# A small vision transformer block: which queue loads the weights and patches of chunk 0, and in what order

## The chip, the cores and the metric

One core of one Trainium2 chip runs the kernel. The metric is device time in microseconds (us) for one execution, the median of several runs. Engines are called PE (TensorE; PEld is its weight load), DVE (VectorE), ACT (ScalarE), POOL (GpSimd) and SP (SyncE). SP and ACT issue the DMAs of this kernel, each on a queue of its own; SPq and ACTq in a row mean the issuing instruction.

## The reference, cut to what matters

32 images of 3x96x96 become 36 patches each, are projected to 256 numbers per patch, get a class token and a position, and pass through one attention and one feed-forward block with post-layer-norms. All is float32.

```python
tokens = einsum('bnd,ed->bne', patchify(x), W) + b        # 36 patches of 768 numbers, 256 outputs
h = concatenate([cls, tokens], axis=1) + pos_embedding     # 37 tokens per image
h = layernorm(h + attention(h, Wp, bp, Wv, Wo))            # causal; scores from sigmoid(h @ Wp + bp)
h = layernorm(h + ffn(h, gamma, beta, fc1_q, fc1_scales, fc1_bias, fc2_q, fc2_scales, fc2_bias))
```

## The kernel before

The host lays the patches out as `in_patches`: 4 chunks of 8 images, 3 colour channels `c`, 128 partitions, 2 halves `ih`, 288 patches. The patch weights `in_tok_W` have the same contraction split: 3 channels, 128 partitions, 2 halves, 256 outputs. A channel of patches is 288 KB (128 rows of 2304 B), a channel of weights 256 KB (128 rows of 2048 B). For channel 0 both are loaded in two halves (144 KB and 128 KB, rows of 1152 B and 1024 B); the other channels come whole.

PE works in a fixed order, each step behind its own semaphores. `keep_busy` multiplies the identity 12 times, `turn_weights_of_subsets` is one tiny matmul, then chunk 0 is projected: `first_products` (channel 0; waits for `w0_in[ih]` and `x0_in[ih]`), `more_products(1)` and `more_products(2)` (each waits for `w_in[c]` and `x_in[0][c]`). After that PE takes the first three of six steps of chunk 1 (`project(1, 0)`, waits for `x_in[1][c]`), then `values_and_signs(0)`, which waits for the tokens of chunk 0 (`hT_ready`, written by DVE), the class tokens, `wvp_in` (the 296 KB of value and path weights) and `bias_step` 7, and then the rest of chunk 1. From there on the program alternates attention on tiles of 3 images, the projections of chunks 2 and 3, and the feed-forward of 10 token blocks, all written out by hand.

The small vectors are: `columns_sb` (45 KB, rows of 360 B: biases, class token, positions), which DVE needs for `posb` (L707, L708) and the class tokens; three copies of `bp` (0.2 KB each) into `bias_f`, which POOL zeroes first (`bias_step` 1, L259) and then splits in five instructions (L295 to L303); and `b2` (the feed-forward bias of 1 KB read 128 times, 128 KB), which POOL needs only for the first carry.

SP issues, without a wait, the patches of chunk 0 and 1, `wvp`, the patches of chunks 2 and 3, `wo`, and the feed-forward weights and scales (four arrays of 1 MB). ACT issues the two halves of `wT` channel 0, the columns, `wT` channels 1 and 2, loads its Exp table, and issues `bias_f` three times and `b2`. ACT's first computation is `signs_of(0)` (L625).

Of the kernel before, what the change touches and what calls it, by code (L numbers as in the profile page):

```python
# [6 lines left out]
ACT = mybir.ActivationFunctionType  # L7
# [8 lines left out]
def vit_block(nc, patches_in, tok_in, columns_in, wvp_in_rows, bp, wo_in_rows, fc1_q, fc1_scales, fc2_q, fc2_scales,  # L16
              fc2_bias, out):

    B, T, D = out.shape
    NP = T - 1  # L20
    CHUNKS, C, _, KC, CP = patches_in.shape
    KT = C * KC
    E2 = D // 128
# [43 lines left out]
    def rows(t):  # L67
        return images(t) * T

    def there(t):  # L70
        return 0 <= t < TILES

    def width(b):
        return 128 if b else FIRST
# [4 lines left out]
    def tokens_of(b):  # L79
        return slice(first_token(b), first_token(b) + width(b))  # L80

    def in_pair(b):
        at = width(b - 1) if b % 2 else 0
        return slice(at, at + width(b))

    def pair_width(p):
        return width(2 * p) + width(2 * p + 1)

    with ExitStack() as ctx:
        def sb(name, shape, dt=F32):  # L90
            return ctx.enter_context(nc.sbuf_tensor(name, shape, dt))
# [4 lines left out]
        def sem(name):  # L96
            return ctx.enter_context(nc.semaphore(name))
# [21 lines left out]
        wT = sb("wT", [128, C, KC, D])  # L119
# [52 lines left out]
        w0_in = [sem(f"w0_in{i}") for i in range(KC)]  # L172
        x0_in = [sem(f"x0_in{i}") for i in range(KC)]
        w_in = [sem(f"w_in{i}") for i in range(C)]
# [35 lines left out]
        def by_group(ap, n):  # L210
            return ap.rearrange("p (g n) -> p g n", g=HG)[:, :, 0:n]
# [4 lines left out]
        def hidden_block(p, j):  # L216
            return bank_s[:, j, :].rearrange("p (i n) -> p i n", i=2)[:, :, 0:pair_width(p)]
# [6 lines left out]
        @block.sync  # L224
        def _(sp):
            def patch_block(chunk, c):
                sp.dma_start(xT[:, chunk, c], patches_in[chunk, c]).then_inc(x_in[chunk][c], 16)

            for ih in range(KC):
                sp.dma_start(xT[:, 0, 0, ih], patches_in[0, 0, :, ih]).then_inc(x0_in[ih], 16)  # L230
            patch_block(0, 1)
            patch_block(0, 2)
            for c in range(C):
                patch_block(1, c)
            sp.dma_start(wvp[:], wvp_in_rows).then_inc(wvp_in, 16)
            for chunk in (2, 3):
                for c in range(C):
                    patch_block(chunk, c)
            sp.dma_start(wo[:], wo_in_rows).then_inc(wo_in, 16)
            sp.dma_start(q1[:], fc1_q).then_inc(q1_in, 16)  # L240
            sp.dma_start(s1[:].rearrange("p g n -> p (g n)"),
                         fc1_scales.rearrange("(o g) n -> o (g n)", o=1).broadcast_to([128, G1 * F])).then_inc(s1_in, 16)
            sp.dma_start(q2[:], fc2_q).then_inc(q2_in, 16)
            sp.dma_start(s2[:].rearrange("p g n -> p (g n)"),
                         fc2_scales.rearrange("(o g) n -> o (g n)", o=1).broadcast_to([128, G2 * D])).then_inc(s2_in, 16)
            for b in range(OUTS):
                sp.wait_ge(fin_ready, b + 1)
                sp.dma_start(out_flat[tokens_of(b), :], fin[b % 2][0:width(b), :]).then_inc(stored[b % 2], 16)
            sp.wait_ge(stored[0], 16 * ((OUTS + 1) // 2))
            sp.wait_ge(stored[1], 16 * (OUTS // 2))  # L250
# [352 lines left out]

        @block.scalar
        def _(act):
            for ih in range(KC):
                act.dma_start(wT[:, 0, ih], tok_in[0, :, ih]).then_inc(w0_in[ih], 16)
            act.dma_start(columns_sb[:], columns_in).then_inc(columns_in_sem, 16)
            for c in range(1, C):
                act.dma_start(wT[:, c], tok_in[c]).then_inc(w_in[c], 16)  # L610
            act.preload_act_table(ACT.Exp)

            act.wait_ge(bias_step, 1)
            for part in range(PARTS):
                act.dma_start(bias_f[32 * part:32 * part + 1], bp.rearrange("(o n) -> o n", o=1)).then_inc(bias_in, 16)
            act.dma_start(b2[:], fc2_bias.rearrange("(o n) -> o n", o=1).broadcast_to([128, D])).then_inc(b2_in, 16)

            def signs_of(t):
                n = rows(t)
                act.wait_ge(proj_psum, t + 1)  # L620
                if t > 0:
                    act.wait_ge(phi_ready, t)
                else:
                    act.wait_ge(consts, 1)
                act.activation(signs[0:n, :, FIRST_SIGN:FIRST_SIGN + DEPTH],  # L625
                               bank_p[0:n, D:D + HD].rearrange("p (h d) -> p h d", d=DEPTH), ACT.Tanh,
                               scale=0.5).then_inc(signs_ready, 1)

            def values_of(t):
                n = rows(t)  # L630
                if t > 1:
                    act.wait_ge(ctx_psum, t - 1)
                act.activation(values[t % 2][0:n, :], bank_p[0:n, 0:D], ACT.Copy).then_inc(values_ready, 1)

            def phi_columns(t):
                n = rows(t)
                act.wait_ge(phi_psum, t + 1)
                if t > 0:
                    act.wait_ge(score_psum, t)
                act.activation(phi_q[:, :, 0:n], by_group(bank_p[:, 0:HG * R], n), ACT.Copy)  # L640
                act.activation(phi_k[:, :, 0:n], by_group(bank_p[:, 0:HG * R], n), ACT.Copy,
                               scale=weight_col[:, 0:1]).then_inc(phi_copied, 1)

            def exponentials(t):
                n = rows(t)
                act.wait_ge(score_psum, t + 1)
                if t > 0:
                    act.wait_ge(ctx_psum, t)
                scores = bank_s[0:n, :, 0:HG * R].rearrange("p i (g q) -> p i g q", g=HG)
                act.activation(probs[0:n, :, :, 0:n], scores[:, :, :, 0:n], ACT.Exp, scale=1.0 / DEPTH).then_inc(exp_ready, 1)  # L650

            def silu_of(p, j):
                act.wait_ge(y_psum, 4 * p + j + 1)
                if p > 0:
                    act.wait_ge(z_psum, 4 * p)
                for i in range(2):
                    f = 2 * j + i
                    last = act.activation(act2[:, f, 0:pair_width(p)], hidden_block(p, j)[:, i], ACT.Silu,  # L658
                                          bias=b1_col[:, f:f + 1])
                last.then_inc(act_ready, 1)  # L660

            def normed_columns(b):
                w = width(b)
                act.wait_ge(n2T_psum, b + 1)
                if b > 3:
                    act.wait_ge(y_psum, 4 * (b // 2 - 1))
                for e in range(E2):
                    last = act.activation(hnT[b // 2 % 2][:, e, in_pair(b)], bank_o[:, e * 128:e * 128 + w], ACT.Identity,  # L668
                                          scale=gamma_col[:, e:e + 1], bias=beta_col[:, e:e + 1])
                last.then_inc(hnT_ready, 1)  # L670

            act.wait_ge(columns_in_sem, 16)
            act.wait_ge(weight_ready, 1)
            signs_of(0)
            values_of(0)
            for a in range(LAST):
                phi_columns(a)
                if a == FIRST_Z_AT + 1:
                    act.wait_ge(z_psum, 2)
                    act.activation(z_parts[:], bank_z[:, 0:D], ACT.Copy).then_inc(z_parts_ready, 1)  # L680
                if a - 1 in HIDDEN_AT:
                    act.preload_act_table(ACT.Exp)
                exponentials(a)
                if there(a + 1):
                    signs_of(a + 1)
                    values_of(a + 1)
                if a in TURN_AT:
                    normed_columns(TURN_AT[a])
                if a in HIDDEN_AT:
                    act.preload_act_table(ACT.Silu)  # L690
                    for j in range(4):
                        silu_of(HIDDEN_AT[a], j)
            for b in (OUTS - 2, OUTS - 1):
                normed_columns(b)
            for j in range(4):
                silu_of(OUTS // 2 - 1, j)
# [218 lines left out]
```

## Time and profile before

| | |
|---|---|
| median of 3 runs (lowest, highest) | 148.2 us (148.1, 148.22) |
| span of the profiled execution | 147.2 us |
| PE busy | 138.4 us, 94% |
| DVE, ACT, POOL busy | 72.9, 56.1, 47.1 us |
| granted PE clock, mean | 0.991 of full speed |
| DMA | 10.64 MB, nearly all in the first 26 us |

The span runs from the first to the last instruction of one profiled execution; it is the only time recorded for that execution, and 1.0 us shorter than the median of the runs. Rates in the profile are in GB/s, that is thousands of bytes per us, while sizes of DMAs are in KB of 1024 bytes. A DMA "lands" when the last of its DMA engines has reported.

### The profile page before, as it was taken

To read this page: it belongs to the slowest core of one execution; us is meant where nothing else is said; L and a number is where in the kernel's file an instruction comes from. 1 tells how busy PE (TensorE), PEld (TensorE's weight loads), DVE (VectorE), ACT (ScalarE), POOL (GpSimd) and SP (SyncE) were. 2 spreads that over 40 slices of the span, in tenths; PEclk is the share of its full clock that TensorE was granted. 3 is DMA by queue.
4 is the path that set the end of the run, shared out by engine and by line. 5 is a ranking of instruction groups with operands and counts; after the bars stand their busy time and mean duration, and the time that the engine had idled before them with its cause. 6 is when DMAs were issued, how large, how long until landed. Compare 5 with 4: busy or idle time off the path is not lost.

```text
span 147.2 us, 2700 instructions
## 1 busy us (share of the span) xinstructions
PE 138.4 (94%) x1028; PEld 109.4 (74%) x1028; DVE 72.9 (50%) x146; ACT 56.1 (38%) x124; POOL 47.1 (32%) x125
## 2 busy tenths in 40 slices
PE   6849999999999999999999999999999999999970
PEld 6537777757768956788787778877888878788850
DVE  2022215847779567792275968128775047430141
ACT  1200141504256656465682356567055422235000
POOL 6021104217037045562083255118352023720022
PEclk9999999999999999999999999999999999999996
DMA  4999999200000000001000100100010100110011
GB/s 141 283 305 394 424 427 427 120 0 4 0 0 2 4 4 0 13 1 36 0 0 4 36 0 4 36 0 0 0 40 0 36 0 0 40 36 0 0 38 36
DMA packets 4962, 10.64 MB, mean 72 GB/s; under 512 B 694, under 2 KB 2518, under 8 KB 4438
## 3 DMA queue, kind: packets, MB, share of 16 engines
q1 hardware_dynamic: 4080, 9.51, 17.1%
q10 hardware_dynamic: 870, 0.96, 2.4%
q8 instruction: 8, 0.13, 0.4%
q14 instruction: 4, 0.03, 0.1%
HBM read 9.26 MB, written 1.21 MB: 71 GB/s over the span
## 4 chain that ended last, share of the span: by engine, by line
PE 87%; DMA 5%; DVE 3%; ACTq 1%; POOL 1%; issue 1%; POOLq 0%
PE bank_s L504 22%; PE bank_z L536 19%; PE bank_z L404 10%; DMA wT<-in_tok_W 5%; PE bank_p L419 4%; PE bank_s L441 4%; PE bank_w L456 3%; PE bank_p L420 3%; PE bank_o L475 3%; PE bank_o L476 3%; PE bank_w L460 3%; PE bank_w L536 2%; PE bank_o L482 2%; PE bank_w L404 2%; PE bank_p L429 2%; DVE w L797 2%
## 5 line engine op out<-in xcount | busy, mean ns | idle before, releaser
L504 PE MATMUL bank_s<-hnT,w 128*128 128x256 f32 (+1 forms) x160 | 32.9, 364 | 0.0
L504 PEld LDWEIGHTS bank_s<-hnT,w 128*128 128x128 f32 x160 | 28.7, 190 | 3.8 <-ACT hnT L668 0.4
L536 PE MATMUL bank_z<-w,act 128*128 128x256 f32 x128 | 30.0, 381 | 0.0
L536 PEld LDWEIGHTS bank_z<-w,act 128*128 128x128 f32 x128 | 23.5, 190 | 3.0
L658 ACT ACTIVATE act<-bank_s,columns_sb 128x256 f32<-128x256 f32 (+1 forms) x40 | 16.1, 454 | 18.5 <-PE bank_s L504 18.5
L322 POOL TENSOR_TENSOR rstd<-var,exponents 128x3 f32<-128x3 f32 (+1 forms) x10 | 8.7, 870 | 37.6 <-DVE var L757 37.4
L744 DVE RECIPROCAL recip<-bank_w 128x222 f32<-128x222 f32 (+1 forms) x11 | 16.4, 1495 | 1.0 <-PE bank_w L460 1.0
L404 PE MATMUL bank_z<-xT,wT 128*128 128x288 f32 x60 | 16.4, 415 | 0.0
L640 ACT ACTIVATE phi_q<-bank_p 128x222 f32<-128x222 f32 (+1 forms) x11 | 3.9, 351 | 27.4 <-PE bank_p L429 27.4
L751 DVE BATCH_NORM_STATS2 stats<-bank_o 128x6 f32<-128x256 f32 (+1 forms) x10 | 4.3, 431 | 17.8 <-PE bank_o L476 17.7
L404 PEld LDWEIGHTS bank_z<-xT,wT 128*128 128x128 f32 x60 | 10.9, 190 | 3.0
L650 ACT ACTIVATE probs<-bank_s 111x888 f32<-111x888 f32 (+1 forms) x11 | 9.8, 888 | 6.7 <-PE bank_s L441 6.6
L739 DVE TENSOR_TENSOR probs<-probs,allowed 111x888 f32<-111x888 f32 (+1 forms) x11 | 11.6, 1053 | 1.4 <-ACT probs L650 1.4
L668 ACT ACTIVATE hnT<-bank_o,columns_sb 128x128 f32<-128x128 f32 (+1 forms) x20 | 7.9, 452 | 11.1 <-PE bank_o L482 11.1
L340 POOL TENSOR_TENSOR fvar<-fmv,quarter_eps 128x1 f32<-128x1 f32 (+1 forms) x10 | 1.9, 188 | 27.9 <-DVE fmv L785 27.9
L766 DVE TENSOR_SCALAR n<-bank_o,mv,rstd 128x256 f32<-128x256 f32 (+1 forms) x10 | 5.4, 542 | 8.6 <-POOL rstd L322 8.6
L311 POOL TENSOR_TENSOR signs<-signs 111x8 f32<-111x8 f32 (+1 forms) x11 | 4.3, 389 | 16.8 <-ACT signs L625 16.8
L777 DVE SCALAR_TENSOR_TENSOR res<-bank_z,carry 128x256 f32<-128x256 f32 x8 | 3.4, 421 | 12.0 <-PE bank_z L536 10.6
L419 PE MATMUL bank_p<-wvp,hT 128*111 128x296 f32 (+1 forms) x22 | 8.1, 452 | 0.0
L335 POOL TENSOR_TENSOR carry<-carry,b_quarter 128x256 f32<-128x256 f32 (+1 forms) x10 | 7.2, 722 | 0.8
L792 DVE TENSOR_SCALAR fin<-res,fmv,frstd 128x256 f32<-128x256 f32 (+1 forms) x10 | 4.1, 411 | 6.7 <-POOL frstd L342 6.6
L625 ACT ACTIVATE signs<-bank_p 111x40 f32<-111x40 f32 (+1 forms) x11 | 2.2, 203 | 13.5 <-PE bank_p L421 13.5
(102 smaller groups left out, 195.7 us busy)
## 6 DMA issues: line engine op xcount, KB each, us to landing
xT<-in_patches SPq DMA_DIRECT2D x11, 288.0 KB, 8.6
q<-in_fc_q SPq DMA_DIRECT2D x2, 1024.0 KB, 12.4
s<-in_fc_scales SPq DMA_DIRECT2D x2, 1024.0 KB, 14.3
out<-fin SPq DMA_DIRECT2D x9, 128.0 KB, 1.7
wT<-in_tok_W ACTq DMA_DIRECT2D x2, 256.0 KB, 7.6
wvp<-in_wvp SPq DMA_DIRECT2D x1, 296.0 KB, 9.5
xT<-in_patches SPq DMA_DIRECT2D x2, 144.0 KB, 2.8
wT<-in_tok_W ACTq DMA_DIRECT2D x2, 128.0 KB, 3.0
```

The source lines that it names most:

```text
L322: pool.tensor_tensor(rstd3[0:w, :], var3[0:w, :], exponents[0:w, :], ALU.pow).then_inc(rstd3_ready, 1)
L335: pool.tensor_tensor(carry[b % 4][0:w, :], carry[b % 4][0:w, :], b2_quarter[0:w, :], ALU.add).then_inc(carry_step, 1)
L404: last = mm(token_bank(chunk, e)[:, 0:CP], wT[:, c, ih, e * 128:(e + 1) * 128], xT[:, chunk, c, ih], start=(k == 0), stop=(k == KT - 1))
L419: mm(bank_p[0:n, 0:D + HD], hT[:, 0, columns(t)], wvp[:, 0, :], start=True, stop=False)
L441: last = mm(bank_s[0:n, i, g * R:g * R + n], phi_k[32 * i:32 * (i + 1), g, 0:n], phi_q[32 * i:32 * (i + 1), g, 0:n], start=True, stop=True)
L504: last = mm(block[:, i], w1[:, e, f * 128:(f + 1) * 128], hnT[p % 2][:, e, 0:n], start=(e == 0), stop=(e == E2 - 1))
L536: last = mm(z_bank(b)[0:w, 0:D], act2[:, f, in_pair(b)], w2[:, f, :], start=(f == 0), stop=(f == FB - 1))
L650: act.activation(probs[0:n, :, :, 0:n], scores[:, :, :, 0:n], ACT.Exp, scale=1.0 / DEPTH).then_inc(exp_ready, 1)
L658: last = act.activation(act2[:, f, 0:pair_width(p)], hidden_block(p, j)[:, i], ACT.Silu, bias=b1_col[:, f:f + 1])
L668: last = act.activation(hnT[b // 2 % 2][:, e, in_pair(b)], bank_o[:, e * 128:e * 128 + w], ACT.Identity, scale=gamma_col[:, e:e + 1], bias ...
L739: tt(by_head, by_head, keep.broadcast_to([n, H, n]), ALU.mult).then_inc(probs_ready, 1)
L744: dve.reciprocal(recip[:, :, 0:n], by_group(bank_w[:, HG * R:2 * HG * R], n)).then_inc(recip_ready, 1)
```

## The change

The weights of chunk 0 move from ACT's queue to SP's and stand there in turn with the patches: half 0 of weights and patches, half 1 of both, then channel 1 of both, channel 2 of both. ACT's queue keeps the columns (now first), the three `bias_f` copies and `b2`, all ahead of the table load. No transfer changes its size or shape, and no computation changes.

```diff
             for ih in range(KC):
+                sp.dma_start(wT[:, 0, ih], tok_in[0, :, ih]).then_inc(w0_in[ih], 16)
                 sp.dma_start(xT[:, 0, 0, ih], patches_in[0, 0, :, ih]).then_inc(x0_in[ih], 16)
-            patch_block(0, 1)
-            patch_block(0, 2)
+            for c in range(1, C):
+                sp.dma_start(wT[:, c], tok_in[c]).then_inc(w_in[c], 16)
+                patch_block(0, c)
             for c in range(C):
                 patch_block(1, c)
...
         def _(act):
-            for ih in range(KC):
-                act.dma_start(wT[:, 0, ih], tok_in[0, :, ih]).then_inc(w0_in[ih], 16)
             act.dma_start(columns_sb[:], columns_in).then_inc(columns_in_sem, 16)
-            for c in range(1, C):
-                act.dma_start(wT[:, c], tok_in[c]).then_inc(w_in[c], 16)
-            act.preload_act_table(ACT.Exp)
-
             act.wait_ge(bias_step, 1)
             for part in range(PARTS):
                 act.dma_start(bias_f[32 * part:32 * part + 1], bp.rearrange("(o n) -> o n", o=1)).then_inc(bias_in, 16)
             act.dma_start(b2[:], fc2_bias.rearrange("(o n) -> o n", o=1).broadcast_to([128, D])).then_inc(b2_in, 16)
+            act.preload_act_table(ACT.Exp)
```

## Rows read from the trace of the kernel before

**Rows 1.** The page's chain that ended last, by engine.
```profile
PE 87%; DMA 5%; DVE 3%; ACTq 1%; POOL 1%; issue 1%; POOLq 0%
```

**Rows 2.** The chain in order of time, first 16 us: start, length (us), what.
```profile
2.19 7.09 DMA wT<-in_tok_W
9.27 0.04 issue
9.32 1.24 PE bank_p L392 x4
10.56 0.97 PE bank_o L392 x4
...
14.92 0.50 PE bank_p L419 x2
```

**Rows 3.** Waits of the span: us in total, times, longest.
```profile
POOL bias_parts L295 <- DMA bias_f<-in_bp: 6.8, 1, 6.8
DVE posb L707 <- DMA columns_sb<-in_columns: 3.3, 1, 3.3
PE bank_p L392 <- DMA wT<-in_tok_W: 2.6, 1, 2.6
```

**Rows 4.** Timeline, first 16 us: start, length (us), engine, line, what.
```profile
0.79 0.89 ACTq L607 DMA_DIRECT2D wT<-in_tok_W  x2
0.79 0.86 SPq L230 DMA_DIRECT2D xT<-in_patches  x2
0.93 0.13 POOL L259 MEMSET bias_f<- 96x40 f32 x1
1.70 2.33 SPq L227 DMA_DIRECT2D xT<-in_patches  x5
4.07 1.48 SPq L235 DMA_DIRECT2D wvp<-in_wvp  x1
4.30 0.36 ACTq L616 DMA_DIRECT2D b<-in_fc_bias  x1
4.38 0.41 PEld L384 LDWEIGHTS bank_p<-xT,wT 128*128 128x128 f32 x2
14.52 0.42 PEld L419 LDWEIGHTS bank_p<-wvp,hT 128*111 128x111 f32 x2
```

**Rows 5.** DMA issues, one by one: KB, us from issue to landing.
```profile
wT<-in_tok_W ACTq DMA_DIRECT2D x1, 128.0 KB, 3.1
xT<-in_patches SPq DMA_DIRECT2D x1, 288.0 KB, 6.1
xT<-in_patches SPq DMA_DIRECT2D x1, 288.0 KB, 7.0
wT<-in_tok_W ACTq DMA_DIRECT2D x1, 256.0 KB, 8.0
wvp<-in_wvp SPq DMA_DIRECT2D x1, 296.0 KB, 9.5
b<-in_fc_bias ACTq DMA_DIRECT2D x1, 128.0 KB, 8.0
```

**Rows 6.** Windows: stretch and length, busy us of each engine, PEclk, DMA share, GB/s.
```profile
0.00:4.00 4.00, 2.56 (x12) 2.42 (x12) 0.96 (x4) 0.84 (x1) 2.26 (x25) 1.00 0.52 157
4.00:6.00 2.00, 2.00 (x9) 1.53 (x8) 0.16 (x1) 0.44 (x1) 0.00 (x0) 1.00 0.81 214
6.00:9.00 3.00, 0.70 (x3) 0.19 (x2) 0.81 (x6) 0.00 (x0) 0.00 (x0) 1.00 1.03 373
9.00:11.00 2.00, 1.68 (x7) 1.37 (x8) 0.00 (x0) 0.00 (x0) 0.89 (x4) 1.00 1.01 244
11.00:13.00 2.00, 2.00 (x10) 1.58 (x9) 0.46 (x1) 0.00 (x0) 0.55 (x2) 1.00 1.01 383
13.00:26.00 13.00, 13.00 (x80) 9.58 (x83) 3.86 (x7) 2.93 (x9) 2.08 (x7) 1.00 1.03 425
```

**Rows 7.** DMA queues from 9 to 11 us (q1 is SP's, q10 ACT's).
```profile
q1 hardware_dynamic: 180, 0.37, 51.2%
q10 hardware_dynamic: 126, 0.12, 49.6%
```

## The prediction

> **What bounds the kernel now.** I read the chain that ended last first: PE is 87% of it and DMA 5% [rows 1]. In order of time, the DMA part is one piece at the start: the second 256 KB of patch weights, channel 1, are issued by ACT at 2.19 us and land 7.09 us later, at 9.28; `more_products(1)` (L392) starts at 9.32 [rows 2]. The list of waits gives the price: PE idles 2.6 us there and for no other DMA; two other DMA waits, of POOL and DVE, are longer but lie off the chain [rows 3]. After 9.32 PE runs without a gap worth naming, so a microsecond won or lost at this gate is one won or lost at the end, as long as no later gate takes over. The next gate that could is `values_and_signs(0)`: PE loads its first weights at 14.52 [rows 4], and `wvp`, issued at 4.07 and 9.5 us on its way, lands at 13.57 [rows 4, 5]. That is 0.95 us of slack. The question is therefore only when the last of weights and patches of channel 1 lands in the new order.
>
> **How bytes turn into landings.** The queues must be weighed by bytes moved. The windows [rows 6] give, summed, 0.63 MB moved by 4 us, 1.06 by 6, 2.18 by 9, 2.66 by 11 and 3.43 by 13. When both queues have work they move about the same number of packets, one packet a row of an array, whatever its size; from 9 to 11 us it was 180 on SP's queue and 126 on ACT's [rows 7]. With even turns, weights channel 1 are complete after 512 packets of each queue: ACT's 256 KB of weights, 45 of columns, 256 of weights; SP's 288 KB of channel 0 and twice 288 KB. That is 1421 KB = 1.455 MB, moved at 6 + 0.40/0.373 = 7.1 us. It landed at 9.28, 2.2 us later. The same reckoning for other arrays: channel 2 of the patches (issued at 1.70 + 0.47 = 2.17, five issues in 2.33 us) comes to the same 7.1 and landed at 8.3, lag 1.2; the next patch block (issued at 2.64, 7.0 us under way) is at 2.01 MB, 8.6 us, landed 9.6, lag 1.1; `wvp` with all before it is 2965 KB = 3.04 MB, 12.0 us, landed 13.6, lag 1.6; weights channel 2 (issued at about 2.67) 8.6 us, landed 10.7, lag 2.1; `b2` with everything due before it 2.44 MB, 10.1 us, landed 12.3, lag 2.2 [rows 4, 5, 6]. So arrays on SP's queue landed 1.1 to 1.6 us after the bytes say so, on ACT's 2.1 to 2.2.
>
> **The change part by part.** *Removed:* the two later patch blocks that stood ahead of or beside channel 1's weights. Ahead of the gate now stand both halves of channel 0 (256 + 288 KB) and channel 1 of both arrays (256 + 288), on one queue: 1088 KB. *Beside it:* ACT's queue now holds the columns from 0.79, the three copies of `bias_f`, which wait only for a memset that ends at 1.06 [rows 4], and `b2`, which so is issued near 2.3 to 2.5 instead of 4.30 (columns 0.45 us, three small issues of about 0.35). It has 128 packets and takes turns with SP's while those of weights and patches pass; all of it goes ahead of the gate. That makes 1261 KB = 1.291 MB against 1.455 before, and by the old curve 6 + 0.23/0.373 = 6.6 us. But `b2` is dear: the stretch from 9 to 11 us, when it was the work of ACT's queue, moved 244 GB/s where the stretch ahead moved 373 and the one behind 383, and its packets, a third of the bytes of SP's, took as much engine time in total (49.6% for 126 against 51.2% for 180) [rows 6, 7]. 2 x 129 = 0.26 MB were not moved, 0.69 us at 373. This loss comes to lie ahead of the gate: 7.3 us. The bounds of this term are 0 (the slow stretch had another cause) and 0.9.
>
> The dip from 4 to 6 us (214 GB/s) [rows 6] falls where the columns' 128 small packets pass and is in the old curve already; the columns now pass at the start instead, beside channel 0's halves. These landed 3.1 us after issue at the latest, near 4.3 [rows 4, 5], and `first_products` starts at 4.38 and is done before 7, so a delay of channel 0 by up to some 2 us hides in the wait for channel 1.
>
> *Issue.* SP needs about 0.43 us per issue (two in 0.86, five in 2.33) [rows 4]. Patches of channel 1 are the sixth, so issued from 0.79 + 5 x 0.44 = 3.0 us to 3.4, against the 7.3 us at which their bytes would have passed: hidden. The halves come at 0.44 us each instead of in pairs, which can leave the DMA engines short at the start; I take 0.1 us for it, between 0 and 0.4. The eighth issue on SP took 1.48 us [rows 4], as if the queue were full; the eighth is now patches of channel 2, and a delay of 1 us there leaves its bytes still behind others. The gate is then 7.4 plus a lag. SP's lags were 1.1 to 1.6; I take 1.3, the middle: 8.7 us, and PE starts at 8.75 instead of 9.32, 0.57 us earlier. With ACT's lag of 2.2 it would be 9.6.
>
> The Trainium skill ("DMA: Bandwidth & Descriptors", section "Issuing engines are not separate DMA queues") says that DMAs of all issuing engines run on the same 16 DMA engines and interleave, and that issuing from several engines saves only sequencer time. By that alone the move to one queue buys no bandwidth and costs issue time; what is left of the gain is order.
>
> *What comes behind.* Channel 2 of both arrays is 544 KB more, 0.557/0.373 = 1.5 us behind the gate, while `more_products(1)` lasts 1.24 + 0.97 - 0.25 = 1.95 [rows 2]: hidden. Each block of chunk 1 follows 0.8 us apart, ahead of PE. `wvp` has the same bytes ahead of it as before, so lands near 13.6; PE now wants it at 14.52 - 0.57 = 13.95. Covered, by 0.35. The bias chain and `posb` come earlier and cost nothing, having been covered before. The table load stands now behind ACT's issues, which are through near 3 us; ACT computes first near 16. PE's clock was 1.00 in every stretch to 13 us [rows 6] with an idle of 2.6 us; a shorter one gives no reason for a fall.
>
> **Sum.** 147.2 - 0.57 = 146.6 of span; the runs stand 1.0 above it: 148.2 - 0.6 = 147.6 us.
>
> **The rivals.** *A, the forecast:* the order saves 0.3 to 0.9 us. For it: the bytes. Against: everything turns on the lag. 147.6; chance 0.45.
> *B, `wvp` becomes the gate:* if `b2` isn't dear, the new gate is 6.7 + 1.2 = 7.9 us and would save 1.4, but PE then waits for `wvp`, which caps the gain at 0.95 (more, if `wvp` is itself some tenths earlier). For it: the two scale arrays, also one row or two read for all partitions, are among what moves at 425 GB/s from 13 to 26 us [rows 6]. Against: the dip while `b2` passes [rows 7]. 147.2; chance 0.15.
> *C, no difference:* fewer bytes ahead of the gate, but `b2` and a lag of 1.7 to 2.0, since the last of two arrays must now land: gate 9.1 to 9.4. 148.2 within 0.3; chance 0.22.
> *D, slower:* the lag isn't the queue's but that of a DMA engine that fell behind in the slow stretches, and it is 2.2 or more for whichever array closes the gate; `b2` and the columns now put both slow stretches ahead of it. 7.4 + 2.2 = 9.6, and 9.9 with the higher bounds of issue: PE starts 0.3 to 0.6 later, 148.5 to 148.8. It decides from the point where patches of channel 1 land after 9.28. For it: 2.1 to 2.2 was seen three times; against: SP's arrays never had it. Chance 0.18.
>
> **How the numbers follow.** About 0.2% (0.3 us) is what a measurement of this kernel can tell from no change. Faster: A and B, 0.60; same: C, 0.22; slower: D, 0.18. The range leaves out a tenth on each side: from B with an early `wvp` (147.0) to the near end of D (148.5). The forecast's own range is 147.3 to 147.9.
>
> **What the profile would show.** Right: the wait of L392 ends near 8.7 on `xT` or `wT` with 2.0 us of idle; `b2` lands before patches of channel 1; the rate dips while `b2` passes, between 3.5 and 6.5 us; `wvp` lands near 13.6, before PE wants it; all behind is shifted as a block. Wrong: an idle of PE ahead of L419 (B), a landing of channel 1 after 9.28 (D), a first product later than 6 us, or a PE gap that wasn't there behind 15 us.

## The result: 1.4% slower, and the profile after

| | before | changed |
|---|---|---|
| median of 4 runs (lowest, highest) | 148.16 us (148.1, 148.22) | 150.51 us (148.95, 151.04) |
| ratio, 95% interval | | 1.0137 (1.0101 to 1.0173) |
| span of the profiled execution | 147.2 us | 148.8 us, of a run of 150.72 us |

I had forecast 147.6 us. A ratio leaves out executions over 1.5% above the fastest of the same kernel, so where it is called a lower bound below, the slowest are not in it. The four runs of the changed kernel fall apart by the granted clock: 150.72, 150.31 and 151.04 us had spans of 148.8, 148.3 and 149.0 at a mean clock of 0.986 to 0.989; 148.95 us had a span of 147.1 at 0.998.

The chain of the changed kernel in order of time (start, length in us, what) answers to [rows 2]:

```profile
3.13 5.98 DMA xT<-in_patches
9.10 0.14 issue
9.24 2.13 PE bank_p L394 x4
11.37 1.74 PE bank_o L394 x4
13.11 0.97 PE bank_p L394 x4
14.08 0.97 PE bank_o L394 x4
...
16.50 0.50 PE bank_p L421 x2
```

The gate is now the patches of channel 1, landed at 9.10, and PE starts behind it at 9.24: 0.08 us earlier than in the execution shown of before. But the first eight matmuls then take 2.13 + 1.74 = 3.87 us where they took 1.24 + 0.97 = 2.21 [rows 2]. The windows (stretch, length, busy us of PE, PEld, DVE, ACT, POOL, then granted clock, DMA share, GB/s) say why:

```profile
4.00:6.00 2.00, 2.00 (x7) 1.35 (x5) 1.01 (x7) 0.03 (x1) 1.38 (x6) 1.00 0.76 147
...
9.00:10.00 1.00, 0.76 (x2) 0.65 (x3) 0.00 (x0) 0.00 (x0) 0.00 (x0) 0.69 1.04 409
10.00:11.00 1.00, 1.00 (x3) 0.72 (x3) 0.00 (x0) 0.00 (x0) 0.00 (x0) 0.50 1.04 409
11.00:12.00 1.00, 1.00 (x3) 0.69 (x3) 0.00 (x0) 0.00 (x0) 0.00 (x0) 0.50 1.04 410
12.00:13.00 1.00, 1.00 (x4) 0.69 (x3) 0.00 (x0) 0.00 (x0) 0.00 (x0) 0.60 1.05 410
```

The third figure from the end is the clock: 0.50 (1.2 instead of 2.4 GHz) from 10 to 12 us, where it was 1.00 before [rows 6]; by 0.69 and 0.60 in the slices around, it fell near 9.4 and rose near 12.8. And from 4 to 6 us only 147 GB/s were moved, against 214 [rows 6]. The timeline of PE shows what it did ahead of the fall:

```profile
4.39 1.33 PE L386 MATMUL bank_p<-xT,wT 128*128 128x288 f32 x2
5.51 0.88 PE L386 MATMUL bank_o<-xT,wT 128*128 128x288 f32 x2
7.58 0.72 PE L386 MATMUL bank_p<-xT,wT 128*128 128x288 f32 x2 [1.19 <-DMA xT<-in_patches]
8.14 0.65 PE L386 MATMUL bank_o<-xT,wT 128*128 128x288 f32 x2
9.24 1.17 PE L394 MATMUL bank_p<-xT,wT 128*128 128x288 f32 x2 [0.45 <-DMA xT<-in_patches]
```

The figure in brackets is the idle time before and what ended it. There is a gate that wasn't there: half 1 of channel 0. The DMA issues, one by one (KB, us to landing), give its patches, `b2`, and the patches of channel 1:

```profile
xT<-in_patches SPq DMA_DIRECT2D x1, 144.0 KB, 5.3
...
b<-in_fc_bias ACTq DMA_DIRECT2D x1, 128.0 KB, 5.3
...
xT<-in_patches SPq DMA_DIRECT2D x1, 288.0 KB, 6.0
```

144 KB, issued at 2.17, need 5.3 us and land near 7.4, beside `b2` (issued at 2.36, landed 7.7). Before they had landed by 4.3. Behind all this the kernel is as it was; `wvp` landed at 13.4, long before PE wanted it at 16.1.

### The profile page after: what moved, and what is told of

It is laid out like the page before. It is cut to its first block, busy times and chain, and to the rows that moved or that the text cites. A ratio compares the mean times of both kernels' runs of the same rounds, so it can differ in the third digit from the quotient of the medians.

```text
span 148.8 us, 2700 instructions
## 1 busy us (share of the span) xinstructions
PE 140.9 (95%) x1028; PEld 110.7 (74%) x1028; DVE 73.0 (49%) x146; ACT 56.1 (38%) x124; POOL 48.1 (32%) x125
## 4 chain that ended last, share of the span: by engine, by line
PE 87%; DMA 4%; DVE 3%; SPq 1%; issue 1%; POOL 1%; POOLq 0%
PE bank_s L506 22%; PE bank_z L538 19%; PE bank_z L406 10%; PE bank_p L421 4%; DMA xT<-in_patches 4%; PE bank_s L443 4%; PE bank_w L458 3%; PE bank_p L422 3%; PE bank_o L477 3%; PE bank_o L478 3%; PE bank_w L462 2%; PE bank_w L538 2%; PE bank_p L394 2%; PE bank_o L484 2%; PE bank_w L406 2%; PE bank_o L394 2%
## 5 line engine op out<-in xcount | busy, mean ns | idle before, releaser
L319 POOL TENSOR_TENSOR signs<-signs 111x16 f32<-111x16 f32 (+1 forms) x11 | 7.9, 722 | 0.9
```

The source lines that it names most:

```text
L319: pool.tensor_tensor(signs[0:n, :, 10:12], s4_s34, s5, ALU.mult).then_inc(pairs_step, 1)
```

## The experiments

*The kernel before again.* Nineteen executions of it, run with the first four experiments, had spans of 145.7 to 146.8, median 146.2, with times 1.8 us above them. The execution shown of before, with 147.2, lies outside them; of 46 more beside the later experiments one was longer, 147.4. In none of the 65 was the mean clock under 0.991.

> The kernel before, unchanged, profiled again. Since 19 executions of it had spans near 146.2 us with times near 148.0, and the execution shown of before had a span of 147.2, its gate at 9.3 us should be about 1 us late. Theory: in a usual execution the weights of channel 1 land near 8.3 us and the rest is the same. Rival: the extra microsecond of span lies elsewhere and the gate is again at 9.3.

Edit: none. Measured: 148.03 us, span 146.2, and the gate in its chain a microsecond earlier than in [rows 2]:

```profile
2.19 6.11 DMA wT<-in_tok_W
8.30 0.04 issue
8.34 1.24 PE bank_p L392 x4
```

PE waited 0.6 us for it, not 2.6. One microsecond of that is the earlier gate; the rest is PE itself, whose eight matmuls on channel 0 ended at 7.8 and not at 6.7, at a clock that both profiles give as 1.00. The columns landed 4.1 us after their issue here and 6.3 in the execution shown of before, so more than one transfer was late there; why stays open.

This execution has the median span. Against it the changed kernel's profiled execution adds up: `more_products(1)` starts at 9.24 instead of 8.34, 0.90 us later, and its first eight matmuls take 3.87 us instead of 2.21, 1.66 more. Together that is 2.56 us, and the spans differ by 2.6 (148.8 against 146.2). Where the clock did not fall, the span was 147.1.

*The changed kernel again.*

> The changed kernel, unchanged, in more executions, beside the next one. Theory (b2 lets half 1 of the patches land late, and on top of it the clock falls in most but not all executions): spans in two groups, near 147 with the mean granted clock at 0.99 or more from the end alone, and 148.3 to 149 with the fall behind 9 us; median time 149 to 151. Rival (the first four executions were a bad draw): median within 0.5 us of 148.

Edit: none. Measured: 149.22 us median of 12. Nine executions had spans of 146.5 to 147.6 (clock 0.995 to 0.999), three 148.5 to 148.8 (clock 0.988 or 0.989). The profiled one is of the second kind, and half 1 landed at 8.1. Its PE timeline, and its window from 9 to 11 us:

```profile
5.51 0.65 PE L386 MATMUL bank_o<-xT,wT 128*128 128x288 f32 x2
8.23 0.72 PE L386 MATMUL bank_p<-xT,wT 128*128 128x288 f32 x2 [2.07 <-DMA xT<-in_patches]
8.79 1.04 PE L386 MATMUL bank_o<-xT,wT 128*128 128x288 f32 x2
9.64 2.26 PE L394 MATMUL bank_p<-xT,wT 128*128 128x288 f32 x4
```
```profile
9.00:11.00 2.00, 2.00 (x5) 1.11 (x5) 0.00 (x0) 0.00 (x0) 0.00 (x0) 0.50 1.05 412
```

Here the clock had fallen by 9.0, after a single idle of 2.07 us and with PE busy since 8.23. Two groups of spans came as expected, but the fall came in 3 of 12 executions, where I had expected most of them, and after 3 of 4 in the first measurement. The ratio is 1.0073 (1.0041 to 1.0105), a lower bound.

*`b2` later.*

> The changed kernel, but ACT loads its table and waits for the weights of channel 2 before it issues b2. Theory (b2 in turn with the first arrays is what holds back the patches of channel 0, half 1, which landed at 7.4 us): they land near 4.7, the patches of channel 1 near 7.5 to 8.2 instead of 9.1, PE keeps its full clock, wvp near 13.5 is the next gate, 147.2 to 147.5 us. Rival (one queue for both arrays is slower by itself, or the columns and bias vectors at the head of ACT's queue do it): half 1 still lands after 6.5 and the time stays at 149 to 151.

```diff
-            act.dma_start(b2[:], fc2_bias...broadcast_to([128, D])).then_inc(b2_in, 16)
             act.preload_act_table(ACT.Exp)
+            act.wait_ge(w_in[2], 16)
+            act.dma_start(b2[:], fc2_bias...broadcast_to([128, D])).then_inc(b2_in, 16)
```

Measured: 147.36 us (ratio 0.9962, 0.9937 to 0.9988, a lower bound). Eight of ten spans were 145.3 to 145.8, two were 146.9 and 147.5 without a lower clock, which stays unexplained. The patches of half 1 and of channel 1, and the window from 4 to 6 us:

```profile
xT<-in_patches SPq DMA_DIRECT2D x1, 144.0 KB, 3.4
...
xT<-in_patches SPq DMA_DIRECT2D x1, 288.0 KB, 3.8
```
```profile
4.00:6.00 2.00, 2.00 (x7) 1.36 (x6) 1.18 (x7) 0.00 (x0) 1.33 (x6) 1.00 0.93 296
```

They landed at 5.6 and 6.9 instead of 7.4 and 9.1, at twice the rate. PE waits for no DMA at all: `more_products(1)` starts at 7.48, straight behind the products of channel 0. The theory held in its cause; half 1 landed 0.9 us later than it said, channel 1 0.6 us or more earlier, and `wvp`, landed at 12.5, did not become the gate that it named.

*Is it the single row?*

> The changed kernel, but b2 is filled from 128 different rows of 1 KB of the patch weights instead of one row of 1 KB read 128 times (its values are then not the bias; the transfer has the same size and place). Theory (b2 is slow because all DMA engines read the same row): its packets take near 50 ns instead of 105, half 1 of the patches lands near 5.2, patches of channel 1 near 8.2, full clock, 147.3 to 147.8. Rival (any 128 packets in turn cost this, or it is the start of reads from new arrays): landing near 7 and 9, 149 to 151.

```diff
-            act.dma_start(b2[:], fc2_bias...broadcast_to([128, D])).then_inc(b2_in, 16)
+            act.dma_start(b2[:], tok_in[2, :, 1]).then_inc(b2_in, 16)
```

Here `b2` holds part of the patch weights and not the bias. Measured: 147.51 us (0.9973, 0.9955 to 0.999). DMA queues (packets, MB, share of the 16 DMA engines' time) of the changed kernel from 4 to 6 us, then of this one from 4 to 5.2 us, then its window:

```profile
q1 hardware_dynamic: 159, 0.20, 43.1%
q10 hardware_dynamic: 103, 0.10, 32.8%
```
```profile
q1 hardware_dynamic: 205, 0.27, 73.1%
q10 hardware_dynamic: 143, 0.13, 32.2%
```
```profile
4.00:6.00 2.00, 1.90 (x8) 1.11 (x7) 1.03 (x7) 0.03 (x1) 1.41 (x6) 1.00 1.03 347
```

A packet of ACT's queue took 0.328 x 16 x 2 us / 103 = 102 ns in the changed kernel and 0.322 x 16 x 1.2 / 143 = 43 ns here. Same size, same place in the queue, other addresses: 347 GB/s instead of 147, half 1 landed at 5.5, channel 1 at 7.2. So `b2` is dear because one row of 1 KB is read 128 times, not because it is there. That the row belongs to an array not read before, a rival named ahead of the run, is not separated by this edit; but `wvp` too is read for the first time, and in the changed kernel it passed before 13.4 us, at 408 to 410 GB/s.

*Early `b2` in the old order.*

> The kernel before, with b2 issued on ACT behind the two halves of weights of channel 0 and ahead of the columns. Theory (early b2 is dear wherever it stands): channel 0 is not hurt, weights of channel 1 land near 10.2 instead of 9.3, 149.1 us, or 150.5 and more if the clock falls as well. Rival (b2's price arises only on the single queue): within 0.3 us of 148.2.

```diff
             for ih in range(KC):
                 act.dma_start(wT[:, 0, ih], tok_in[0, :, ih]).then_inc(w0_in[ih], 16)
+            act.dma_start(b2[:], fc2_bias...broadcast_to([128, D])).then_inc(b2_in, 16)
             act.dma_start(columns_sb[:], columns_in).then_inc(columns_in_sem, 16)
```

Measured: 151.7 us, median of 4 (1.0212, 1.0139 to 1.0285, a lower bound). In the profiled run (149.7 us) weights of channel 1 landed at 9.95, against 8.30 in the kernel before, and PE waited 3.2 us in one piece with its clock at 1.00; the other three had mean clocks of 0.982 to 0.989 and spans of 149.9 to 150.9. Early `b2` is dear on two queues too.

*`b2` late in the old order.*

> The kernel before with only b2 held back until the weights of channel 2 have landed. Theory (b2 stood behind everything that PE waits for): same as before within 0.3 us, wvp lands some tenths earlier, unused. Rival (b2 costs there too): 0.5 us or more faster, as the late b2 was on the single queue.

The edit is one line, `act.wait_ge(w_in[2], 16)` ahead of `b2`. Measured: 148.1 us (1.0006, 0.9989 to 1.0023). There `b2` stood behind all that PE waits for and cost it nothing. The dip of [rows 6] from 9 to 11 us is gone (409 GB/s), unused.

*Two queues in order of use.*

> Patches on SP as before; ACT issues the four weight arrays, then the columns, and b2 only once the weights of channel 2 have landed. It differs from the changed kernel with b2 late in the queue of the weights. Theory (the gain of that one, 0.67 us, comes from the order of bytes ahead of the gate): here patches of channel 2 and chunk 1 still share the engines ahead of the gate, so it gains half or less, 147.7 to 148.1. Rival (two queues in order of use are as good, the columns were the trouble): 147.4 or less.

```diff
-            act.dma_start(columns_sb[:], columns_in).then_inc(columns_in_sem, 16)
             for c in range(1, C):
                 act.dma_start(wT[:, c], tok_in[c]).then_inc(w_in[c], 16)
+            act.dma_start(columns_sb[:], columns_in).then_inc(columns_in_sem, 16)
             act.preload_act_table(ACT.Exp)
...
+            act.wait_ge(w_in[2], 16)
             act.dma_start(b2[:], fc2_bias...broadcast_to([128, D])).then_inc(b2_in, 16)
```

Measured: 147.41 us (0.9952, 0.9934 to 0.997). My theory said half the gain or less; it fell, and the rival held. Against the kernel with only `b2` late, the one difference is that the columns stand behind the weights: weights of channel 1 landed at 7.8 instead of 8.6 in the two profiles, the medians are 0.7 us apart, and the intervals of the two ratios lie apart. The columns are 45 KB, but 128 packets. If the queues take even turns, as the prediction assumed ([rows 7] has 180 packets against 126, so this is rough), each of them lets a packet of 2304 B of SP's pass: 288 KB, by this estimate 0.8 us at 373 GB/s [rows 6]. The time that the single queue gained with `b2` late comes as well from taking 128 small packets from in front of the weights. It does not show that the queues land their arrays alike: channel 1 landed at 6.9 there and at 7.8 here, but in both profiles PE runs without a gap from channel 0 into `more_products(1)`, so neither landing set the time.

*Are the columns in front harmful on the single queue?*

> The changed kernel with the columns issued behind b2 instead of first, so that only their place changes. Theory (b2 does it, the columns are harmless): half 1 of the patches still lands after 6.5 us or later, patches of channel 1 near 9, time 149 to 151 as for the changed kernel. Rival (the columns' 128 rows of 360 B in front are what starts the jam): half 1 near 5.5, under 148.

The edit moves the columns' issue behind that of `b2` in the changed kernel. Measured: 150.5 us median of 9 (1.0095, 1.0048 to 1.0142, a lower bound), half 1 landed at 8.0 and channel 1 at 9.3 in the profiled run. The columns did not start the jam. Six of the nine executions had spans of 148.3 to 150.2 and mean clocks of 0.969 to 0.991, so the clock seems to fall here too; the profiled one, in which PE waited 1.42 and 0.17 us, kept 1.00.

*The clock.*

> The changed kernel with 5 identity transposes on PE behind the products of half 0 and 3 behind those of half 1, no DMA touched. Theory (1.7 us of the loss is PE at half clock from 9.7 to 13.1 us, after it idled piecemeal): the clock stays at 1.00 there, L394 starts at 9.2 and takes 3.9 us for its 16 matmuls instead of 5.8, 148.1 us or a tenth or two more. Rival (the half clock is a consequence of something else than idle): no change, 150 to 151.

```diff
             def first_products():
                 for ih in range(KC):
...
+                    keep_busy((5, 3)[ih])
```

(`keep_busy` takes the number of its transposes.) Measured: 149.09 us median of 4 (1.0075, 1.0052 to 1.0099), mean clocks 0.992 to 1.0. PE's timeline of the profiled run, with half 1 landing even later, at 8.3:

```profile
6.47 1.21 PE L374 MATMUL bank_z<-ident 128*128 128x128 f32 x5
8.48 0.72 PE L386 MATMUL bank_p<-xT,wT 128*128 128x288 f32 x2 [0.80 <-DMA xT<-in_patches]
9.04 0.65 PE L386 MATMUL bank_o<-xT,wT 128*128 128x288 f32 x2
9.52 0.49 PE L374 MATMUL bank_z<-ident 128*128 128x128 f32 x3
9.89 1.21 PE L395 MATMUL bank_p<-xT,wT 128*128 128x288 f32 x4
10.93 1.13 PE L395 MATMUL bank_o<-xT,wT 128*128 128x288 f32 x4
```

No matmul at half speed behind the gate: the 16 take 3.9 us, as the theory said. But they start at 9.9 and not at 9.2, and the time is 0.8 us or more above the 148.1 to 148.3 expected; the median span, 147.15, equals that of the changed kernel's executions without a fall, 147.2. Nor do four executions prove that filler keeps the clock: with 6 falls in 16 executions of the changed kernel, four without one have a chance of 0.15 by themselves. That the fall costs 1.5 us is shown (spans of 148.3 to 149.0 against 146.5 to 147.6); that filler work prevents it is not shown.

*Can the better version start sooner?*

> The changed kernel with b2 late and KEEP_BUSY 8 instead of 12, since with b2 late PE is never without data and starts on channel 0 only at 4.4 us, behind its busy work, while the first halves landed at 3.5. Theory (PE's own start bounds that version): the first products start near 3.6 us, and 0.3 to 0.8 us are gained, 146.6 to 147.1. Rival (the landings of half 1 at 5.6 and channel 1 at 6.9 are then the bound, or the clock rises later or falls): no gain or a loss, with a new wait at L386 or L394.

The edit, on the changed kernel with `b2` late, is `KEEP_BUSY = 8`. Measured: 147.68 us (0.9986, 0.9965 to 1.0008). PE started on channel 0 at 3.67 instead of 4.39, but its matmuls stayed slow longer: here the pair of matmuls on `bank_o` of half 1,

```profile
6.70 1.17 PE L386 MATMUL bank_o<-xT,wT 128*128 128x288 f32 x2
```

takes 1.17 us where the version with 12 took 0.65 (at 7.00). The profile gives the clock as 1.00 in both, so it does not show what slows them. `more_products(1)` began at 7.66 against 7.48. What was won at the start was paid back by slower matmuls: no gain, as the rival said, though without a new wait for a DMA.

## Why the prediction was wrong

**What bounds the kernel.** The place was right, apart from the new wait for half 1: one gate, `more_products(1)`, and everything behind it shifts as a block. Its size was wrong. I took 9.28 us and an idle of 2.6 us from one execution; the one with the median span has 8.30 and 0.6. The warning was in my own sum: I wrote that the runs stand 1.0 above the span, while every execution measured since stands 1.7 to 2.1 above its own. By that, the span shown belonged to an execution about 0.8 us slower than the median. Against that gate a start at 8.75 us is 0.4 us later than before. The same sum redone from the rows of the execution with the median span (155, 227, 374 and 259 GB/s in the stretches of [rows 6] to 11 us) gives, as an estimate, bytes at 6.6, 0.6 for `b2`, 0.1 for issue and SP's lag of 1.1: 8.4 against a gate of 8.30, no change. The whole forecast gain was lost in this step.

The rest of the miss, in spans, is 148.8 instead of 146.6 for the profiled execution: 0.49 us because PE started at 9.24 and not at 8.75, and 1.66 us of half clock, a term that the sum put at nothing.

**`b2` goes ahead of the gate and is dear.** Right as a mechanism, and its price was the mis-sized term: 0.69 us of lost rate and 0.35 for its 128 KB, 1.04 together. Measured by holding it back, it costs 2.2 us at the patches of channel 1 (6.9 against 9.1) and 1.9 at half 1 of channel 0 (5.6 against 7.4). That the gate, forecast at 8.7, came as near as 9.1 is luck: without `b2` my terms give 7.7 where 6.9 was measured, so they were 0.8 us too high and the price of `b2` 1.2 us too low. The step that says channel 0's delay "by up to some 2 us hides" failed: half 1 landed 3 us later than before. I had placed `b2` beside channel 1's arrays; it took its turns with the patches of half 1.

**The lag of 1.3 us** is a term that no run isolates. Reckoned as in the prediction, from each run's own rates, the lag of channel 1 on SP's queue was 1.6 us in the changed kernel (bytes through at 7.5, landed at 9.1) and 0.6 with `b2` late (6.3 and 6.9). On ACT's it was 1.3 in the kernel before with the median span (7.0 and 8.3), not the 2.2 of the execution shown, and 2.1 with two queues in order of use (5.7 and 7.8). So it is no constant of a queue; whether it is longer on ACT's, and what sets it, stays open.

**The clock.** The step that a shorter idle "gives no reason for a fall" failed. The idle was shorter in sum (1.19 + 0.45 us against 2.62) and the clock fell nevertheless, in 6 of 16 executions. Before the fall PE had done four matmuls between 4.4 and 6.4, waited, done four more, and waited again; in the execution shown of before it had done all eight without a break and then idled in one piece, without a fall. But the second wait is not needed, as the repeated run shows (one idle of 2.07 us, clock down by 9.0), and the pattern does not always bring a fall, as the profile with the columns behind shows. What decides it stays open. None of my rivals had a fall of the clock. The Trainium skill ("TensorE: Matmul & The Clock Gate", section "Part 1: The HAM clock gate") has the clock set by how busy PE has been recently, at one of two levels; the trace agrees on the levels, 1.00 and 0.50.

**Rivals.** B's mechanism, `wvp` as gate, appeared nowhere; C, 148.2 within 0.3, is excluded by both samples of the changed kernel (150.51 and 149.22). D, slower, had the right sign, the right place, the patches of channel 1, and part of the reason, the slow stretch of `b2` ahead of the gate. But it charged this to a lag of 2.2 us or more, where the lag came out at 1.6, and it had neither the wait for half 1 nor the clock; its 148.5 to 148.8 us is short of 150.51. Its test, a landing behind 9.28, was taken from the untypical execution, and so says "not D" at 9.10, though PE starts later than it usually did. `wvp`, the issue times (0.43 us each, none of them in the way) and everything behind 16 us came as forecast.

**Shared DMA engines.** With `b2` on ACT's queue the two queues together moved 147 GB/s from 4 to 6 us, and SP's patches landed late with it; without it, 296. The Trainium skill ("DMA: Bandwidth & Descriptors", section "Issuing engines are not separate DMA queues") says that DMAs of all issuing engines run on the same 16 DMA engines and interleave, and the trace agrees. In time, order of use on two queues and on one gave 0.9952 and 0.9962, with intervals that overlap.

## What to carry to other kernels

Compare the profiled span, plus what usually lies around it, with the median before building on a gate of that execution; a profile is one draw, and here its largest idle was 2.6 us where the execution with the median span had 0.6. When a change frees a queue, ask what now goes early on it: an array that reads one short row for all partitions belongs behind everything that an engine waits for. Where two queues share the engines, so do small packets: here 128 of them in front of the weights cost 0.7 us. A wait put in the middle of PE's first work can go with a fall of its clock (here 6 of 16 executions, 1.5 us each), which costs more than the wait itself.

## What the runs showed of the hardware that I had not expected

- One row of 1 KB read 128 times: 102 ns per packet against 43 ns for 128 different rows, and 147 against 347 GB/s for all that was moved from 4 to 6 us.
- With two queues in turn, 45 KB in 128 packets in front of an array put off its landing by 0.8 us in the two profiles (7.8 against 8.6) and the median time by 0.7.
- Half clock from 9.4 to 12.8 us made eight matmuls take 3.87 us instead of 2.21, and cost 1.5 us of span. It came and went from one execution of the same kernel to the next (6 of 16), once after a single idle of 2.07 us, and not after one of 2.62 or, in one profile, 3.23 us.
- Starting PE 0.7 us earlier by less filler work brought nothing, since the first matmuls then stayed slow longer (1.17 us for a pair that took 0.65), at a clock that the profile gives as 1.00.
